# POOL's embedding gathers tied in eight steps to PE's pair products two tiles back (DLRM tower, one core)

## The chip, the cores and the metric

The kernel runs on one core of a Trainium2 chip. The core has a matrix engine (TensorE, PE in the profile; PEld is its weight load), a vector engine (VectorE, DVE), an activation engine (ScalarE, ACT), GpSimd (POOL) and a DMA-issuing engine (SyncE, SP). Each works through its own queue of instructions in order and waits for the others by semaphores. The metric is the time of one execution on the device in microseconds (us), as the median of several runs.

## What is computed

For each of 2048 samples 50 rows of 16 numbers are looked up, one in each of 50 tables. The dot products of all 1225 pairs of rows, together with 16 dense features, go through three layers.

```python
e = jnp.stack([tbl_0[ids[:, 0]], ..., tbl_49[ids[:, 49]]], axis=1)   # 2048 x 50 x 16
gram = jnp.einsum('bid,bjd->bij', e, e)
z = gram[:, _I_IDX, _J_IDX]                    # the pairs i < j
h = jnp.concatenate([z, dense_ctx], axis=1)
h = jnp.maximum(h @ W_top1 + b_top1, 0.0)      # 1241 -> 512
h = jnp.maximum(h @ W_top2 + b_top2, 0.0)      # 512 -> 256
y = h @ W_top3                                 # 256 -> 1
```

29 of the tables are small (1000 or 1250 rows), 21 are big (12500 or 125000 rows).

## The kernel before

The samples are worked in 16 tiles of 128, four of which are a chunk. Small and big tables go different ways.

**Small tables.** DVE compares the row numbers of a chunk with a counter (L389) and so makes one-hot matrices; PE multiplies them with the tables, which it holds in SBUF (L564); ACT copies the result out (L705), DVE picks the right one of two rows (L407), ACT moves it into place (L717). A chunk has 36 slices of such lookups (NSL), each 16 matmuls for a group of four tables; nine slices (PER_SLOT) are done in each tile's slot, for the chunk that follows. The lookups of chunk 0 come first of all, in a start of their own. After every slice PE adds one to the semaphore onehot_used, which starts at 6 (HOT_CREDIT).

**Big tables.** POOL gathers their rows from HBM: for each tile 21 indirect DMAs (L357), one for each table, of 128 rows of 16 numbers. They fill emb, which has room for four tiles (TPC), so that the gathers of tile t wait, from t = 4 on, until DVE has read tile t - 4 (emb_read). Beside this POOL issues six small DMAs at the end of the last tile (L377) and nothing else. Its queue is the plain order of tiles and tables.

**The pairs.** In the slot of tile t, DVE does the following in this order: four compares, set_out of the second half of tile t-1 (L478), the other compares, split_rows of tile t, which waits for the landing of the 21 gathers of t (L445 to L457), the transposes of t (L468), set_out of the first half of t, and the remainder of the products' split of t-2 (L428). set_out writes diag, the block-diagonal operand. PE does in its slot of tile t the pair products of tile t-1 in eight parts (dots, L582 and L583, four pairs of matmuls each), and between the parts the first layer of tile t-3 (L591) and the slices of lookups. At the end of each part of the products gram_done goes up by one; it starts at 16 (GRAM_CREDIT). ACT copies each part out (L689), SP packs the rows of the copy into z_both by DMA (L296), and ACT and DVE split z_both in two halves of less precision for the MLP (L736, L428), whose other layers are L614 and L622. In the last chunk there are no more lookups, and PE does the eight parts of a tile one behind the other.

Once in the kernel, in DVE's slot 0, the remainder of W_top1 is made in one long instruction (L535).

Of the kernel before, what the change touches and what calls it, by code (L numbers as in the profile page):

```python
# [40 lines left out]
TPC = 4  # L41
# [17 lines left out]
NS, NB = len(SMALL), len(BIG)  # L59
# [10 lines left out]
NSL = SOFF[NG]  # L70
# [35 lines left out]
PER_SLOT = NSL // TPC  # L106
# [29 lines left out]
GRAM_CREDIT = 16  # L136
# [3 lines left out]
HOT_CREDIT = RING  # L140
Z_CREDIT = 2
OH_CREDIT = 1


def columns_of(half):
# [4 lines left out]
def tables_of(q):  # L150
    return range(q * GRP, min(NS, (q + 1) * GRP))


def build(nc, small, big, ids_small, ids_sample, ids_big, dense, w1, b1, w2, b2, w3, y):
    ctx = ExitStack()
    with ctx:
        def sb(name, shape, dt):
            return ctx.enter_context(nc.sbuf_tensor(name, shape, dt))

        def sem(name):  # L160
            return ctx.enter_context(nc.semaphore(name))
# [16 lines left out]
        gidx = sb("gidx", [128, NTILES, NB], I32)  # L178
        emb = sb("emb", [128, TPC, NB, DIM], F32)
# [42 lines left out]
        gathered = [sem(f"gathered{t}") for t in range(TPC)]  # L222
# [3 lines left out]
        onehot_used = sem("onehot_used")  # L226
# [7 lines left out]
        gram_done = sem("gram_done")  # L234
# [14 lines left out]
        def piece_of(piece, t, h):  # L249

            r0, nr, c0, ncol, p0, k0 = piece
            return (z[p0:p0 + nr, t % 2, k0:k0 + ncol, h * HB:(h + 1) * HB],
                    gram[r0:r0 + nr, h, c0 * HB:(c0 + ncol) * HB].rearrange("p (j b) -> p j b", b=HB))
# [95 lines left out]

        @block.gpsimd  # L350
        def _(pool):
            def gathers(t):
                if t >= TPC:

                    pool.wait_ge(emb_read, t + 1 - TPC)
                for f in range(NB):
                    pool.indirect_dma_start(  # L357
                        emb[:, t % TPC, f, :], None, big[f],
                        bass.IndirectOffsetOnAxis(ap=gidx[:, t, f:f + 1], axis=0)).then_inc(gathered[t % TPC], 16)

            for s in range(len(SMALL_SIZES)):
                k = SMALL_SIZES[s] // TP // PR
                last = nc.gpsimd.iota(rows[0:TP, s, 0:k], [[1, k]], base=0, channel_multiplier=k,
                                      allow_small_or_imprecise_dtypes=True)
            last.then_inc(rows_made, 1)
            pool.wait_ge(gidx_first, 16)
            gathers(0)
            pool.wait_ge(gidx_rest, 16)
            for t in range(1, NTILES):
                gathers(t)  # L370

            pool.wait_ge(z_split, NTILES - 2 + Z_CREDIT)
            for h in range(2):
                pool.wait_ge(gram_copied, 8 * (NTILES - 1) + 4 * h + 4 + EVAC_CREDIT)
                for piece in PIECES[-POOL_PIECES:]:
                    out, src = piece_of(piece, TPC - 1, h)
                    pool.dma_start(out, src).then_inc(pool_packed[h], 16)  # L377

        @block.vector
        def _(dve):  # L380
# [12 lines left out]
            def pick(n, q):  # L393

                if q == 0:
                    dve.wait_ge(odd_made, n + 1)
                dve.wait_ge(looked_ready, n * NG + (q + 1 + OH_CREDIT))
                cnt = len(tables_of(q))
# [151 lines left out]
        def _(pe):  # L550
            def look_up(n, q, k, banks=(look_ps,)):

                if k == 0 and q + 1 >= len(banks):

                    pe.wait_ge(looked_ready, n * NG + (q + 1 - len(banks) + OH_CREDIT))
                pe.wait_ge(onehot_ready, n * NSL + (SOFF[q] + k + 1))
# [122 lines left out]
        def _(act):  # L679
# [105 lines left out]
            act.sem_inc(mlp_copied, MLPE_CREDIT)  # L785
            act.sem_inc(looked_ready, OH_CREDIT)
            for i in range(2):
# [107 lines left out]
```

## Time and profile before

| | us |
|---|---|
| median of 3 runs | 506.92 |
| lowest, highest | 506.69, 508.84 |
| the profiled execution | 508.45 |
| its span, first to last instruction | 506.5 |
| busy: PE, PEld, DVE | 357.8, 340.3, 269.5 |
| busy: ACT, POOL | 214.5, 361.1 |

The profile is of one execution, and its span is 1.95 us shorter than that execution's own time. Busy times are sums over an engine's instructions; what an engine waits for is in the rows of the groups, behind the second bar, with what released it. "issue" as a releaser means that nothing that the profile shows was waited for. The mean granted clock of TensorE was 0.848 of full speed.

### The profile page before, as it was taken

Reading aid. Unit: us, or ns where it says so; the run is one execution under the profiler, and the core shown is the slowest. Engines: PE = TensorE matmul, PEld = TensorE weight load, DVE = VectorE, ACT = ScalarE, POOL = GpSimd, SP = SyncE. Lnnn points to the kernel's source line nnn. Section 1 sums busy time; section 2 is a strip of 40 time slices with the busy share of each in tenths; the row PEclk is TensorE's granted clock in tenths of the full one; section 3 lists DMA queues with packets and bytes.
Section 4 is the critical chain, followed back from the end, with each engine's and each line's share of the span. In section 5 each row is a group of like instructions: output and inputs, shape, how many; then the busy total and the mean of one; then the engine's idle time right before and its main releaser. Section 6 shows DMA issues by size and latency. Waiting matters only on the chain.

```text
span 506.5 us, 13720 instructions
## 1 busy us (share of the span) xinstructions
PE 357.8 (71%) x5652; PEld 340.3 (67%) x5652; DVE 269.5 (53%) x482; ACT 214.5 (42%) x358; POOL 361.1 (71%) x348
## 2 busy tenths in 40 slices
PE   0676657469493969859594959778498919385787
PEld 0575556469393968749494959667498818385787
DVE  5698999380935747191937557280716052433310
ACT  2347234426282353616482443526293425252521
POOL 6777887787777878777777778787777777774110
PEclk9779678869797897959896998979599978778799
DMA  6964223322423241422424231212122212221110
GB/s 213 408 223 132 53 69 82 100 64 37 117 39 84 50 93 22 92 61 36 109 52 106 41 80 26 53 12 43 27 35 37 40 29 35 35 33 36 25 33 3
DMA packets 63128, 36.23 MB, mean 72 GB/s; under 512 B 52143, under 2 KB 58717, under 8 KB 62941
## 3 DMA queue, kind: packets, MB, share of 16 engines
q1 hardware_dynamic: 51804, 32.36, 21.9%
q0 software_dynamic: 10944, 2.81, 7.3%
q8 instruction: 47, 0.77, 0.7%
q10 hardware_dynamic: 320, 0.18, 0.1%
q14 instruction: 13, 0.10, 0.1%
HBM read 24.26 MB, written 0.13 MB: 48 GB/s over the span
## 4 chain that ended last, share of the span: by engine, by line
POOL 70%; issue 21%; PE 4%; SPq 2%; DMA 1%; DVE 1%; ACT 1%
POOL emb L357 70%; PE mlp_ps L591 2%; SPq L296 2%; DMA gidx<-ids_big 1%; PE mlp_ps L622 0%; DMA emb<-tbl,gidx 0%; PE gram_ps L582 0%; PE gram_ps L583 0%; DMA z_both<-gram 0%; PE mlp_ps L614 0%; DVE turned L468 0%; ACT gram L689 0%; DVE diag L478 0%; ACT h L752 0%; ACT y_sb L759 0%
## 5 line engine op out<-in xcount | busy, mean ns | idle before, releaser
L357 POOL DMA_INDIRECT emb<-tbl,gidx x336 | 357.1, 1063 | 105.0 <-issue 102.1
L582 PE MATMUL gram_ps<-diag,turned 128*128 128x200 f16 x512 | 112.7, 275 | 99.6 <-DVE diag L478 96.9
L689 ACT ACTIVATE gram<-gram_ps 50x784 f32<-50x784 f32 x128 | 102.8, 814 | 171.7 <-PE gram_ps L583 170.1
L591 PE MATMUL mlp_ps<-z_both,w_sb 127*128 127x128 f16 (+1 forms) x2244 | 140.6, 227 | 1.5 <-ACT y_sb L759 0.6
L591 PEld LDWEIGHTS mlp_ps<-z_both,w_sb 127*128 127x128 f16 x2244 | 134.2, 104 | 5.5 <-DVE z_both L428 3.7
L582 PEld LDWEIGHTS gram_ps<-diag,turned 128*128 128x128 f16 x512 | 55.3, 108 | 105.5 <-issue 57.8
L389 DVE TENSOR_SCALAR onehot<-ids_bc,rows 125x2048 f16<-125x2048 f16 (+1 forms) x144 | 94.6, 699 | 36.9 <-PE look_ps L564 33.0
L583 PE MATMUL gram_ps<-diag,turned 128*128 128x200 f16 x512 | 112.0, 274 | 0.0
L564 PE MATMUL look_ps<-parts,onehot 125*128 125x64 f16 x1836 | 74.9, 202 | 38.6 <-DVE onehot L389 24.6
L564 PEld LDWEIGHTS look_ps<-parts,onehot 125*128 125x128 f16 x1836 | 69.4, 104 | 42.3 <-issue 27.6
L445 DVE TENSOR_SCALAR split<-emb 128x160 f16<-128x160 f32 (+1 forms) x32 | 7.2, 274 | 142.6 <-DMA emb<-tbl,gidx 142.6
L583 PEld LDWEIGHTS gram_ps<-diag,turned 128*128 128x128 f16 x512 | 55.5, 108 | 1.6
L478 DVE COPY diag<-turned 32x400 uint32<-32x400 uint32 x128 | 51.2, 400 | 2.7
L468 DVE STREAM_TRANSPOSE turned<-split 128x800 uint32<-128x800 uint32 x32 | 51.0, 1676 | 0.6
L428 DVE SCALAR_TENSOR_TENSOR z_both<-z_both 127x1408 f16<-127x1408 f32 (+1 forms) x17 | 26.4, 1552 | 27.6 <-ACT z_both L736 27.2
L705 ACT ACTIVATE looked<-look_ps 128x1024 f16<-128x1024 f32 (+1 forms) x28 | 26.7, 952 | 28.8 <-PE look_ps L564 26.5
L746 ACT ACTIVATE h<-mlp_ps,b_sb 128x128 f32<-128x128 f32 x64 | 20.0, 364 | 43.4 <-PE mlp_ps L591 43.4
L614 PE MATMUL mlp_ps<-h,w_sb 128*128 128x128 f32 x256 | 32.0, 278 | 0.0
L614 PEld LDWEIGHTS mlp_ps<-h,w_sb 128*128 128x128 f32 x256 | 30.0, 192 | 0.0
L736 ACT ACTIVATE z_both<-z_both 127x1408 f16<-127x1408 f32 (+1 forms) x17 | 22.2, 1308 | 14.3 <-issue 13.0
L717 ACT ACTIVATE split<-looked 128x256 f16<-128x256 f16 (+1 forms) x60 | 21.5, 427 | 0.0
L407 DVE COPY_PREDICATED looked<-odd,looked 128x128 uint32<-128x128 int32 (+1 forms) x60 | 14.4, 287 | 2.0 <-ACT looked L705 2.0
(31 smaller groups left out, 110.8 us busy)
## 6 DMA issues: line engine op xcount, KB each, us to landing
ids_bc<-ids_dram SPq DMA_DIRECT2D x28, 512.0 KB
emb<-tbl,gidx POOLq DMA_INDIRECT x336
z_both<-gram SPq DMA_DIRECT2D x32, 121.0 KB
z_both<-gram SPq DMA_DIRECT2D x32, 90.8 KB
z_both<-w SPq DMA_DIRECT2D x1, 2816.0 KB
z_both<-gram SPq DMA_DIRECT2D x154, 6.2 KB
z_both<-gram SPq DMA_DIRECT2D x32, 60.5 KB
gram<-small SPq DMA_DIRECT2D x2, 512.0 KB, 4.9
```

The lines of the kernel that those rows point to most:

```text
L357: pool.indirect_dma_start(emb[:, t % TPC, f, :], None, big[f], bass.IndirectOffsetOnAxis(ap=gidx[:, t, f:f + 1], axis=0)).then_inc(gathere ...
L389: nc.vector.tensor_scalar(onehot[0:TP, (SOFF[q] + k) % RING, 0:cnt, :], ids_bc[0:TP, q % IDS_BUFS, 0:cnt, :], rows[0:TP, size, k:k + 1], N ...
L428: nc.vector.scalar_tensor_tensor(z_parts[0:KP, t % 2, 1, :, b], z[0:KP, t % 2, :, b], ZSCALE, z_parts[0:KP, t % 2, 0, :, b], ALU.mult, ALU ...
L468: nc.vector.transpose(out, src[:, :, w0:w0 + WORDS]).then_inc(turned_ready, 1)
L478: last = nc.vector.tensor_copy(diag[p, h, :, r, :].bitcast(U32), turned[p, t % 2, h * HALF * NF:(h + 1) * HALF * NF].bitcast(U32) .rearran ...
L564: last = nc.tensor.matmul(banks[q % len(banks)][:, j % GRP // 2, at:at + width], onehot[0:TP, (SOFF[q] + k) % RING, j % GRP, t * TILE:(t + ...
L582: nc.tensor.matmul(o, turned[:, t % 2, b * NF:b * NF + 128], moving, start=True, stop=False)
L583: last = nc.tensor.matmul(o, turned2[:, t % 2, b * NF:b * NF + 128], moving, start=False, stop=True)
L591: return nc.tensor.matmul(mlp_ps[n // 2][:, n % 2, columns], w1_sb[0:KP, k, w, n * 128:(n + 1) * 128], z_parts[0:KP, t % 2, x, k, columns] ...
L614: last = nc.tensor.matmul(mlp_ps[0][:, o, :], w2_sb[:, n, o * 128:(o + 1) * 128], h1[:, n, :], start=(n == 0 and o == 0), stop=(n == N1 - ...
L689: nc.scalar.activation(out, src, ACT.Copy, scale=1.0 / (SCALE * SCALE)).then_inc(gram_copied, 1)
L705: nc.scalar.activation(out, src, ACT.Copy).then_inc(looked_ready, 1)
```

## The change

POOL's 21 gathers of a tile are cut into eight steps of 2, 3, 2, 3, 3, 2, 3 and 3 gathers. Tile 0 has no new wait. In tile 1 step g waits until PE has finished all 36 slices of chunk 0 and g slices of chunk 1. From tile 2 on step g waits until PE has finished g of the eight parts of the pair products of tile t - 2 (and with them all tiles before). The old wait on emb_read stays.

```diff
+STEPS = 8
+LAG = 2
+
+def gathers_of(g):
+
+    return range(g * NB // STEPS, (g + 1) * NB // STEPS)
...
+            def may_gather(t, g):
+
+                if t == 0:
+                    return
+                if t < LAG:
+                    pool.wait_ge(onehot_used, NSL + (g * PER_SLOT // STEPS + HOT_CREDIT))
+                else:
+                    pool.wait_ge(gram_done, 8 * (t - LAG) + g + GRAM_CREDIT)
+
             def gathers(t):
                 if t >= TPC:
 
                     pool.wait_ge(emb_read, t + 1 - TPC)
-                for f in range(NB):
-                    pool.indirect_dma_start(
-                        emb[:, t % TPC, f, :], None, big[f],
-                        bass.IndirectOffsetOnAxis(ap=gidx[:, t, f:f + 1], axis=0)).then_inc(gathered[t % TPC], 16)
+                for g in range(STEPS):
+                    may_gather(t, g)
+                    for f in gathers_of(g):
+                        pool.indirect_dma_start(
+                            emb[:, t % TPC, f, :], None, big[f],
+                            bass.IndirectOffsetOnAxis(ap=gidx[:, t, f:f + 1], axis=0)).then_inc(gathered[t % TPC], 16)
```

No instruction changes its place on its engine. On POOL at the step from tile 0 to tile 1 (tbl_46 is the last big table, tbl_0 the first) the program before has:

```order
L357 DMA emb<-tbl_45,gidx 128x16
L357 DMA emb<-tbl_46,gidx 128x16
L357 DMA emb<-tbl_0,gidx 128x16 [waits gidx_rest]
L357 DMA emb<-tbl_2,gidx 128x16
L357 DMA emb<-tbl_4,gidx 128x16
L357 DMA emb<-tbl_9,gidx 128x16
```

and the changed one at the same place:

```order
L377 DMA emb<-tbl_45,gidx 128x16
L377 DMA emb<-tbl_46,gidx 128x16
L377 DMA emb<-tbl_0,gidx 128x16 [waits onehot_used,gidx_rest]
L377 DMA emb<-tbl_2,gidx 128x16
L377 DMA emb<-tbl_4,gidx 128x16 [waits onehot_used]
L377 DMA emb<-tbl_9,gidx 128x16
```

The gathers stand as they did; the first of a step has a wait more. On POOL at the step from tile 3 to tile 4 the changed program has:

```order
L377 DMA emb<-tbl_46,gidx 128x16
L377 DMA emb<-tbl_0,gidx 128x16 [waits gram_done,emb_read]
L377 DMA emb<-tbl_2,gidx 128x16
L377 DMA emb<-tbl_4,gidx 128x16 [waits gram_done]
L377 DMA emb<-tbl_9,gidx 128x16
L377 DMA emb<-tbl_10,gidx 128x16
L377 DMA emb<-tbl_12,gidx 128x16 [waits gram_done]
```

There the first gather had the wait on emb_read before, and has two waits now.

## Rows read from the trace of the kernel before

**Rows 1.** The page: shares of the chain that ended last, and POOL's largest group.

```profile
POOL 70%; issue 21%; PE 4%; SPq 2%; DMA 1%; DVE 1%; ACT 1%
...
L357 POOL DMA_INDIRECT emb<-tbl,gidx x336 | 357.1, 1063 | 105.0 <-issue 102.1
```

**Rows 2.** Timeline, POOL's first and last gather: start us, us, engine, line [idle before].

```profile
3.96 1.16 POOL L357 DMA_INDIRECT emb<-tbl,gidx  x1 [2.89 <-DMA gidx<-ids_big]
...
462.25 0.94 POOL L357 DMA_INDIRECT emb<-tbl,gidx  x1 [0.31 <-issue]
```

**Rows 3.** Waits of all engines: total us, times, longest.

```profile
ACT gram L689 <- PE gram_ps L583: 170.1, 71, 11.5
DVE split L445 <- DMA emb<-tbl,gidx: 142.6, 14, 17.2
...
PE gram_ps L582 <- DVE diag L478: 96.9, 16, 10.2
```

**Rows 4.** Timeline of POOL, tile 0's last gather to tile 1, and tile 2's first.

```profile
33.23 1.42 POOL L357 DMA_INDIRECT emb<-tbl,gidx  x1 [0.30 <-issue]
34.95 1.02 POOL L357 DMA_INDIRECT emb<-tbl,gidx  x1 [0.30 <-issue]
36.28 1.43 POOL L357 DMA_INDIRECT emb<-tbl,gidx  x1 [0.30 <-issue]
38.02 1.02 POOL L357 DMA_INDIRECT emb<-tbl,gidx  x1 [0.30 <-issue]
...
49.07 1.02 POOL L357 DMA_INDIRECT emb<-tbl,gidx  x1 [0.31 <-issue]
...
68.34 1.01 POOL L357 DMA_INDIRECT emb<-tbl,gidx  x1 [0.31 <-issue]
```

**Rows 5.** Line 357 from 49.05 to 463.5 us: duration ns min/median/max; idle before it.

```profile
L357 POOL DMA_INDIRECT emb<-tbl,gidx x305: 940/945/5690, 49.1 to 462.2; - x153
...
  issue: 92.9, 305
```

**Rows 6.** Timeline of PE from 38 to 60 us: lookup matmuls.

```profile
44.09 0.81 PE L564 MATMUL gram_ps<-parts,onehot 125*128 125x64 f16 x12 [0.31 <-DVE onehot L389]
48.10 3.16 PE L564 MATMUL look_ps<-parts,onehot 125*128 125x64 f16 x64 [3.20 <-DVE onehot L389]
52.46 3.50 PE L564 MATMUL look_ps<-parts,onehot 125*128 125x64 f16 x64 [1.20 <-ACT looked L705]
57.08 0.64 PE L564 MATMUL look_ps<-parts,onehot 125*128 125x64 f16 x16 [1.12 <-ACT looked L705]
```

**Rows 7.** Timeline, two stretched gathers, each with the DVE instruction beside it.

```profile
59.94 6.01 DVE L535 SCALAR_TENSOR_TENSOR w_sb<-z_both,w_sb 127x5632 f16<-127x5632 f32 x1
...
61.08 5.69 POOL L357 DMA_INDIRECT emb<-tbl,gidx  x1 [0.30 <-issue]
...
105.09 1.62 DVE L428 SCALAR_TENSOR_TENSOR z_both<-z_both 127x1408 f16<-127x1408 f32 x1
...
105.18 2.35 POOL L357 DMA_INDIRECT emb<-tbl,gidx  x1 [0.30 <-issue]
```

**Rows 8.** Timeline of DVE: split_rows of tiles 1, 2 and 15.

```profile
76.17 0.40 DVE L445 TENSOR_SCALAR split<-emb 128x160 f16<-128x160 f32 x2
...
98.67 0.44 DVE L445 TENSOR_SCALAR split<-emb 128x160 f16<-128x160 f32 x2 [7.82 <-DMA emb<-tbl,gidx]
...
464.56 0.42 DVE L445 TENSOR_SCALAR split<-emb 128x160 f16<-128x160 f32 x2 [17.19 <-DMA emb<-tbl,gidx]
```

**Rows 9.** Timeline: ends of parts 1, 7 (tile 0), 2, 7 (tile 6); tile 8's steps 2, 7.

```profile
60.98 0.37 PE L583 MATMUL gram_ps<-diag,turned 128*128 128x200 f16 x1
...
76.49 0.25 PE L583 MATMUL gram_ps<-diag,turned 128*128 128x200 f16 x1
...
226.54 0.25 PE L583 MATMUL gram_ps<-diag,turned 128*128 128x200 f16 x1
...
245.81 0.95 POOL L357 DMA_INDIRECT emb<-tbl,gidx  x1 [0.30 <-issue]
...
238.36 0.25 PE L583 MATMUL gram_ps<-diag,turned 128*128 128x200 f16 x1
...
262.97 0.94 POOL L357 DMA_INDIRECT emb<-tbl,gidx  x1 [0.30 <-issue]
```

**Rows 10.** Timeline of POOL: the first gathers of tiles 4, 7, 8 and 14.

```profile
126.02 0.94 POOL L357 DMA_INDIRECT emb<-tbl,gidx  x1 [0.30 <-issue]
...
212.30 0.94 POOL L357 DMA_INDIRECT emb<-tbl,gidx  x1 [0.30 <-issue]
...
239.50 0.94 POOL L357 DMA_INDIRECT emb<-tbl,gidx  x1 [0.30 <-issue]
...
409.78 0.94 POOL L357 DMA_INDIRECT emb<-tbl,gidx  x1 [0.30 <-issue]
```

## The prediction

> **What bounds the kernel now.** I read the chain of waits first. It puts 70% of the span on POOL's gathers and 21% on "issue", which here is the gap between two gathers [rows 1]. The grouped lines say the same from the engine's side: 336 gathers, 357.1 us busy, and 102.1 us of gaps that nothing shown ends [rows 1]. The gathers run back to back from 3.96 us to the last start at 462.25 us, whose work ends at 463.19 us; the only wait that POOL has before the last one is 2.9 us for the row numbers [rows 2]. So POOL needs 459.2 us for its 336 gathers and never stands still. The list of waits shows who pays: DVE waited 142.6 us for gathered rows, PE 96.9 us for DVE's diag, and ACT 170.1 us for PE [rows 3]. Those are the idle times of engines that follow POOL. Behind the last gather comes a fixed tail: DVE reads the rows at 464.56 us, then transposes, pair products, packing and MLP follow, and the span ends at 506.5 us [rows 2, 8]. Any us that POOL loses after its first gather is added to the time, unless the gathers behind it become cheaper.
>
> A gather has a shortest form: 0.94 us and a gap of 0.30 to 0.31 us, so a pitch of 1.25 us [rows 4, 5]. 336 of these would be 420 us; the measured 459.2 us hold 39 us of stretching. The stretched ones lie beside DVE work: 5.69 us beside the w1 remainder (L535, 59.94 to 65.95 us), and 2.35 us beside the 1.62 us of L428 at 105 us [rows 7].
>
> **The change part by part.** Nothing is removed or reordered: the same 336 gathers in the same order on POOL. Added are 120 waits, eight in each of tiles 1 to 15. POOL works through its queue in order, so all later gathers are queued behind a waiting one, and DVE's split of that tile and everything after it wait for those. The three parts are tile 1's first steps, the steps from tile 2 on, and the price of a wait that is already met.
>
> Tile 1, step 0. Before, tile 1's first gather starts at 34.95 us [rows 4]. Now it needs all 36 lookup slices of chunk 0. PE's last twelve matmuls of these start at 44.09 us and end at 44.90 us [rows 6]. So POOL is idle from 34.65 us to about 45.0 us, and step 0's two gathers (1.25 us each) are done at about 47.5 us.
>
> Tile 1, step 1. It needs one slice of chunk 1 more. Those start on PE at 48.10 us, because PE waits there 3.20 us for DVE; 16 of the 64 matmuls that take 3.16 us are one slice, so it is done at about 49.0 us [rows 6]. The third gather of tile 1 starts at about 49.1 us instead of 38.02 us [rows 4]. The steps 2 to 7 need 2 to 7 slices. PE has nine by 57.72 us, at under 1.4 us a slice with its waits, and POOL takes 2.7 to 4 us a step, so they wait for nothing more [rows 6].
>
> What the pause costs. At 49.07 us POOL before starts the eleventh gather of tile 1, and POOL after starts the third: it is eight gathers behind [rows 4]. From 49.07 us to 463.19 us 305 gathers took 414.1 us, which with the gap after the last is 1.359 us each [rows 5]. 8 x 1.359 = 10.9 us. The bounds: at the shortest pitch 8 x 1.25 = 10.0 us; at tile 1's own pitch, (68.34 - 34.95) / 21 = 1.59 us, 12.7 us [rows 4, 5]. I take the mean, since the eight end up in a stretch that holds as much DVE work as any other. One gain lies in this sum already: the ten gathers from 34.95 to 49.07 us took 14.12 us, 1.6 us more than at 1.25 us, and eight of them leave the start's DVE work. A smaller one may come on top: DVE's compares run there without a gather beside them. No row shows such a compare; between nothing and half a us I take nothing, and keep the half for the low end.
>
> A rule to weigh on this. The 5.69 us gather started at 61.08 us and ended 0.8 us after L535 did, so it stood still while L535 ran [rows 7]. The Trainium skill (SBUF — State Buffer, section "Summary: rules for kernel authors") says that when VectorE and GpSimd run together in the conflicting forms, the second to issue fully blocks until the first is done. The trace agrees for this pair. By that rule the late gathers would meet L535 just the same, since POOL is gathering at 60 us in either kernel, so the sum stays.
>
> What does tile 1's delay do to DVE? Before, DVE read tile 1 only at 76.17 us, without waiting for it [rows 8]. After, tile 1's last gather starts about eight gathers late, at 78.6 us, and with 0.94 us of work and 1.4 us to land (last gather done at 463.19 us, DVE at 464.56 us) DVE starts at 81.0 us [rows 2, 8]. So DVE's and PE's work on tile 1 comes 4.8 us late, less than POOL's 11. For tile 2 DVE waited 7.8 us before; it will wait about 14. Nothing is won back there, since POOL sets the pace from then on.
>
> Steps of tile 2 and later. Step g needs g eighths of the products of tile t-2. For tile 2, step 1 needs products that ended at 61.35 us, and step 7 some that ended at 76.74 us; its gathers would start after 79.8 us [rows 9]. For tile 8, with one of the smallest margins of the later tiles, step 2 needed an eighth that ended at 226.79 us and starts at 245.81 us: 19 us in hand; step 7 had 24.4 us [rows 9]. PE's products of t-2 follow the landing of tile t-2, which comes one whole tile of gathers before tile t starts, so both ends shift together. These waits are met each time, and cost 0 us of standing still.
>
> A met wait. The order of the program puts each wait on a gather, with no instruction of its own shown. Before, tiles 4 to 15 have such a wait (emb_read) on their first gather, and the gap ahead of it is 0.30 or 0.31 us, as everywhere (four of the twelve stand in [rows 10]). So 107 single waits cost 0. At 13 places a gather now has two waits, which no gather of before has; their price lies between 0 and one more gap, 0.30 us each, or 3.9 us. I take 0, as the one-wait rows are nearest, and keep 3.9 us for the high end.
>
> **The sum.** 10.9 + 0 + 0 = 10.9 us on the profiled execution of 508.45 us gives 519.35 us. The tail behind the last gather, 45.3 us to the end of the execution, stays. The profiled execution is 1.5 us above the median of the runs shown (506.92 us); on that median the sum is 517.8 us, and that is my number.
>
> **The rivals.**
>
> A, the stretching shrinks and the kernel is not slower. Mechanism: which DVE work a gather meets depends on the phase between the two engines, and the pause shifts the phase. The pitch of a tile does vary: tile 7 took 239.50 - 212.30 = 27.2 us, while tiles 2 to 13 took (409.78 - 68.34) / 12 = 28.45 us on average [rows 4, 10]. If all twelve came down to 27.2 us, 15.0 us would go, and the time is 506.92 + 10.9 - 15.0 = 502.8 us. It decides from 0.9 us a tile on. Against it: from tile 2 on DVE waits for the landing, so the phase is set anew by POOL in each tile, before as after. The rule of the skill named above would allow either sign. I give faster 3% and within half a per cent 2%.
>
> B, the steps bite in the steady state. If the products of t-2 came later than I read, for instance because DVE's second half (set_out) stood behind the wait for tile t-1, then POOL would stop in each tile. For: this is a loop, PE waits for DVE, DVE for POOL, POOL now for PE. Against: DVE issues the second half of tile t-2 ahead of its wait for tile t-1, and the margin is 19 us at tile 8. Were the margin gone and each of 14 tiles 2 us late, it is 517.8 + 28 = 546 us. 4%.
>
> C, the waits have a price. 13 double waits at 0.30 us give 521.7 us, 10%; if all 120 waits cost a gap it is 517.8 + 36 = 554 us, 1%, since twelve rows speak against it.
>
> D, the change does not hold POOL at 34.65 us, because the slices of chunk 0 are done or the count is met early. Then the time stays at 506.9 us. Against: the start value of the semaphore is 6 and the wait is for 42, that is all 36. 1%, and it goes to "same".
>
> **How the numbers follow.** The forecast of 10.0 to 12.7 us has 79%, C's double waits 10%, B 4%, C's full price 1%, A 5%, D 1%. The range: below, 506.7 us (the lowest run) + 10.0 - 0.5, and some 2 us for the phase of the stretching, gives 514; above, 508.8 us (the highest run) + 12.7 us, and part of the double waits, gives 523. This kernel's measurement can tell 0.5%, 2.5 us, from no change. Faster 3%, within 0.5% 3%, slower 94%.
>
> **What the profile after would show.** Right: POOL has one idle stretch of about 10.3 us that ends at PE's L564 near 45 us and one of about 1.4 us near 49 us, and no other before the end of the gathers; tile 2's first gather starts near 79.8 us; the last gather ends near 474 us; the mean pitch from 49 us on is 1.36 us. Wrong: idle stretches of POOL released by the products (B), gaps of more than 0.31 us at the steps (C), a mean pitch below 1.33 us (A), or a first gather of tile 1 before 44 us (D).

## The result and the profile after

The changed kernel takes 518.62 us (median of 10 runs, 516.24 to 521.39), the kernel before 508.06 us (median of 10 runs). The ratio is 1.0208, 95% interval 1.0176 to 1.0240, or 10.6 us more (8.9 to 12.2). The forecast was 10.9 us more, 517.8 us, range 514.0 to 523.0.

The profiled execution took 520.76 us, span 518.8 us. POOL's waits in it (total us, times, longest):

```profile
POOL emb L377 <- issue: 98.4, 323, 0.3
...
POOL emb L377 <- PE gram_ps L584: 12.8, 1, 12.8
...
POOL emb L377 <- PE look_ps L584: 2.2, 4, 1.3
POOL emb L377 <- PE gram_ps L603: 2.1, 7, 0.3
```

One long wait stands there, for a lookup (L584), and a second of 1.3 us. Seven waits are put down to the pair products (L603), none over 0.3 us, and 2.1 us in all is the ordinary gap seven times. So the 112 waits on products in tiles 2 to 15 never held POOL.

The page's chain of waits is no guide here. It gives POOL 43% of the span where it gave 70% before:

```profile
POOL 43%; issue 18%; PE 16%; DVE 12%; DMA 6%; SPq 3%; ACT 1%; DVEq 0%; ACTq 0%; POOLq 0%
```

The run below that keeps only the 112 waits that are always met shows 43% as well, at the time of the kernel before. So a share that moves to PE and DVE means here that the chain followed waits that cost nothing, and not that PE or DVE came to bound the kernel.

The timelines of POOL and PE at the start answer to [rows 4] and [rows 6]:

```profile
46.00 0.94 POOL L377 DMA_INDIRECT emb<-tbl,gidx  x1 [12.75 <-PE gram_ps L584]
47.25 1.13 POOL L377 DMA_INDIRECT emb<-tbl,gidx  x1 [0.30 <-issue]
49.69 1.38 POOL L377 DMA_INDIRECT emb<-tbl,gidx  x1 [1.31 <-PE look_ps L584]
```

```profile
44.41 0.82 PE L584 MATMUL gram_ps<-parts,onehot 125*128 125x64 f16 x12 [0.32 <-DVE onehot L409]
48.41 3.33 PE L584 MATMUL look_ps<-parts,onehot 125*128 125x64 f16 x64 [3.18 <-DVE onehot L409]
```

PE's last lookup of chunk 0 ends at 45.23 us, and POOL's gather starts at 46.00 us, 0.77 us later. This gather has two waits, for the lookups and for its row numbers. The third gather of tile 1 starts at 49.69 us, where before the eleventh and the twelfth stood at 49.07 and 50.40 us: POOL is eight and a half gathers behind.

The end of the gathers, beside [rows 2] and [rows 8], and the stretched gather, beside [rows 7]:

```profile
60.62 6.02 DVE L555 SCALAR_TENSOR_TENSOR w_sb<-z_both,w_sb 127x5632 f16<-127x5632 f32 x1
...
60.94 6.51 POOL L377 DMA_INDIRECT emb<-tbl,gidx  x1 [0.30 <-issue]
...
476.84 0.94 POOL L377 DMA_INDIRECT emb<-tbl,gidx  x1 [0.30 <-issue]
...
479.19 0.42 DVE L465 TENSOR_SCALAR split<-emb 128x160 f16<-128x160 f32 x2 [17.21 <-DMA emb<-tbl,gidx]
```

The last gather ends at 477.78 us, 14.6 us after that of before. The tail behind it is 41.0 us long against 43.3 us, so the two profiled spans are 12.3 us apart; the medians say 10.6 us. The short tail is not the work of the pause: the run with tile 1's waits alone has 43.1 us, and one without any pause (L428 in four pieces) 40.9 us.

Those who follow POOL wait longer, as before in the same order (beside [rows 3]):

```profile
ACT gram L709 <- PE gram_ps L603: 184.0, 70, 15.4
DVE split L465 <- DMA emb<-tbl,gidx: 156.2, 15, 17.3
PE gram_ps L602 <- DVE diag L498: 109.0, 16, 13.1
```

DVE's wait grew by 13.6 us, PE's by 12.1 us and ACT's by 13.9 us. POOL's 13.5 us of extra idle time come back nearly whole in each.

### The profile page after: what moved, and what is told of

It reads as the page before. It is cut to its first block, busy times and chain, and to the rows that moved or that the text cites. A ratio compares the mean times of both kernels' runs of the same rounds, so it can differ in the third digit from the quotient of the medians.

```text
span 518.8 us, 13733 instructions
## 1 busy us (share of the span) xinstructions
PE 359.5 (69%) x5652; PEld 340.5 (66%) x5652; DVE 268.0 (52%) x482; ACT 215.2 (41%) x358; POOL 362.3 (70%) x348
## 4 chain that ended last, share of the span: by engine, by line
POOL 43%; issue 18%; PE 16%; DVE 12%; DMA 6%; SPq 3%; ACT 1%; DVEq 0%; ACTq 0%; POOLq 0%
POOL emb L377 43%; PE mlp_ps L611 8%; DVE onehot L409 3%; DMA emb<-tbl,gidx 3%; PE look_ps L584 3%; DVE turned L488 2%; DMA odd<-ids_sample 2%; PE gram_ps L602 2%; PE gram_ps L603 2%; SPq L305 2%; DVE z_both L448 2%; DVE diag L498 1%; DVE w_sb L555 1%; DVE split L465 1%; DMA gram<-ids_small 1%
## 5 line engine op out<-in xcount | busy, mean ns | idle before, releaser
L602 PE MATMUL gram_ps<-diag,turned 128*128 128x200 f16 x512 | 116.1, 280 | 111.0 <-DVE diag L498 109.0
L602 PEld LDWEIGHTS gram_ps<-diag,turned 128*128 128x128 f16 x512 | 56.2, 110 | 117.9 <-issue 60.9
L603 PE MATMUL gram_ps<-diag,turned 128*128 128x200 f16 x512 | 115.5, 279 | 0.0
L584 PE MATMUL look_ps<-parts,onehot 125*128 125x64 f16 x1836 | 73.3, 200 | 37.0 <-DVE onehot L409 23.3
L584 PEld LDWEIGHTS look_ps<-parts,onehot 125*128 125x128 f16 x1836 | 67.7, 103 | 40.9 <-issue 24.9
L603 PEld LDWEIGHTS gram_ps<-diag,turned 128*128 128x128 f16 x512 | 56.3, 110 | 1.9
L498 DVE COPY diag<-turned 32x400 uint32<-32x400 uint32 x128 | 50.1, 392 | 2.7
L737 ACT ACTIVATE split<-looked 128x256 f16<-128x256 f16 (+1 forms) x60 | 21.5, 426 | 0.0
```

The source lines that it names most:

```text
L498: last = nc.vector.tensor_copy(diag[p, h, :, r, :].bitcast(U32), turned[p, t % 2, h * HALF * NF:(h + 1) * HALF * NF].bitcast(U32) .rearran ...
L584: last = nc.tensor.matmul(banks[q % len(banks)][:, j % GRP // 2, at:at + width], onehot[0:TP, (SOFF[q] + k) % RING, j % GRP, t * TILE:(t + ...
L602: nc.tensor.matmul(o, turned[:, t % 2, b * NF:b * NF + 128], moving, start=True, stop=False)
L603: last = nc.tensor.matmul(o, turned2[:, t % 2, b * NF:b * NF + 128], moving, start=False, stop=True)
```

## The experiments

Theory P: all of the cost is the one pause ahead of tile 1, and what it costs is the number of gathers missed times their pitch. The rivals are a price of the other waits (W), work won back or lost beside the pause (D), and a cost that has to do with the gathers' meeting DVE's work (S against T). The letters are those of the expectations, and not those of the rivals in the prediction. In the expectations "now" and "over the change" mean the changed kernel. Each ratio is to executions of the kernel before made beside that run, and a cost in us below is worked out from the ratio; the plain medians give up to 2 us more or less.

**Tile 1's waits alone.**

```diff
-
-                if t == 0:
-                    return
-                if t < LAG:
+                if t == 1:
                     pool.wait_ge(onehot_used, NSL + (g * PER_SLOT // STEPS + HOT_CREDIT))
-                else:
-                    pool.wait_ge(gram_done, 8 * (t - LAG) + g + GRAM_CREDIT)
```

> Only the eight waits of tile 1 are kept; the waits on the pair products from tile 2 on are gone. Theory P (the whole cost is POOL's one pause ahead of tile 1, about 11 us, and met waits are free): the same as the change with all its waits, ratio to before 1.018 to 1.024, POOL idle 12 to 13 us ahead of tile 1 and 1.3 us ahead of its third gather. Rival W (the waits from tile 2 on, met or not, and the 13 double waits take part of it): ratio 1.00 to 1.015.

Measured: 519.12 us, ratio 1.0229 (1.0179 to 1.0280). That is 11.6 us (9.1 to 14.2), and POOL idled 11.7 us and 1.3 us. It is the whole cost: the interval holds the change's 10.6 us.

**The waits from tile 2 on alone.**

```diff
-
-                if t == 0:
-                    return
-                if t < LAG:
-                    pool.wait_ge(onehot_used, NSL + (g * PER_SLOT // STEPS + HOT_CREDIT))
-                else:
+                if t >= LAG:
                     pool.wait_ge(gram_done, 8 * (t - LAG) + g + GRAM_CREDIT)
```

> Only the waits on the pair products from tile 2 on are kept (112 waits); tile 1 starts freely as before. Theory P: no change, ratio 0.998 to 1.003, and the gap ahead of each gather stays 0.30 to 0.31 us. Rival W: slower by up to 13 x 0.30 = 3.9 us (ratio 1.008), or by more if the steps of tiles 2 and 3 stop POOL, since without the pause tile 2's step 1 has only about 10 us in hand.

Measured: 506.89 us, ratio 1.0008 (0.9974 to 1.0041). POOL's waits:

```profile
POOL emb L372 <- issue: 97.8, 321, 0.3
...
POOL emb L372 <- PE gram_ps L598: 4.3, 14, 0.3
```

The shares of its chain:

```profile
POOL 43%; PE 20%; issue 18%; DVE 9%; DMA 6%; SPq 2%; ACT 1%; DVEq 0%; POOLq 0%; ACTq 0%
```

112 met waits cost nothing that can be measured, twelve double ones among them, and each gap is still 0.3 us. W is out: its 3.9 us would be 1.0077, and one more gap for each of the twelve 1.0071, both above the interval.

**The pause doubled.** One wait on tile 1's first gather, for nine slices of chunk 1 as well.

```diff
-
-                if t == 0:
-                    return
-                if t < LAG:
-                    pool.wait_ge(onehot_used, NSL + (g * PER_SLOT // STEPS + HOT_CREDIT))
-                else:
-                    pool.wait_ge(gram_done, 8 * (t - LAG) + g + GRAM_CREDIT)
+                if t == 1 and g == 0:
+                    pool.wait_ge(onehot_used, NSL + (PER_SLOT + HOT_CREDIT))
```

> One wait alone: tile 1's first gather waits for all 36 slices of chunk 0 and for nine of chunk 1, which end near 58 us. Theory P: at 58.5 us the kernel before starts its 18th gather of tile 1, so POOL is 17 to 18 gathers behind, times 1.36 us = 23 to 25 us, ratio 1.045 to 1.05. Rival D (DVE and PE win some of the pause back, as the start's work runs without gathers beside it): the second half of the pause costs less than the first, ratio 1.03 to 1.04.

Measured: 529.75 us, ratio 1.0425 (1.0368 to 1.0481), 21.5 us.

```profile
58.24 1.05 POOL L372 DMA_INDIRECT emb<-tbl,gidx  x1 [24.52 <-PE look_ps L579]
```

An idle time of 24.5 us costs 21.5 us: a little under what P had (1.045 to 1.05) and a little over what D had (1.03 to 1.04). The 17 gathers missed by then are worth 21.3 us at the shortest pitch of 1.25 us, and 23.1 us at the mean of 1.36 us; the interval (18.7 to 24.4 us) holds both, and it reaches into both theories, so this run alone does not part them. In the trace the last gather ends 22.5 us after that of before.

**A pause at another place.** Tile 2's first gather waits for all products of tile 0; no other new wait.

```diff
-
-                if t == 0:
-                    return
-                if t < LAG:
-                    pool.wait_ge(onehot_used, NSL + (g * PER_SLOT // STEPS + HOT_CREDIT))
-                else:
-                    pool.wait_ge(gram_done, 8 * (t - LAG) + g + GRAM_CREDIT)
+                if t == 2 and g == 0:
+                    pool.wait_ge(gram_done, 8 + GRAM_CREDIT)
```

> One wait alone, at another place: tile 2's first gather waits until PE has finished all eight parts of tile 0's products, near 78 us; the kernel before starts that gather at 68.3 us. Theory P: only the length of the pause counts, 10 to 11 us with eight gathers missed, ratio 1.020 to 1.024. Rival D (the pause costs less where DVE is not yet waiting for POOL): DVE waited 7.8 us for tile 2 in the kernel before, so a pause here would cost the same, but one at tile 1 less; then this run is clearly slower than the change's 1.021, at 1.025 or more.

Measured: 517.70 us, ratio 1.0201 (1.0148 to 1.0255), 10.2 us.

```profile
78.14 0.25 PE L598 MATMUL gram_ps<-diag,turned 128*128 128x200 f16 x1
...
78.66 0.94 POOL L372 DMA_INDIRECT emb<-tbl,gidx  x1 [11.65 <-PE gram_ps L598]
```

The kernel before starts its eighth gather of tile 2 at that time, so seven are missed. The cost is that of the change to within some 3 us. That DVE was late for tile 1 and waiting for tile 2 makes no difference that can be measured: D wanted 1.025 or more, which is the very end of the interval, and the ratio itself lies below the change's 1.021. So D is not borne out, though these runs can't exclude an effect of 2 or 3 us.

POOL starts here 0.27 us after PE's last matmul (78.39 us), and not 0.77 us. This gather has one wait, tile 1's first has two. The same 0.27 us stand ahead of every gather that PE's products released in the next run, and 0.77 or 0.78 us ahead of tile 1's first gather in each run where it waited for the lookups. So the half us more goes with a second wait behind one that is not met; no run takes that second wait away.

**A lag of one tile.** The change with the products of t-1, which takes the margin away.

```diff
-
-                if t == 0:
-                    return
-                if t < LAG:
+                if t == 1:
                     pool.wait_ge(onehot_used, NSL + (g * PER_SLOT // STEPS + HOT_CREDIT))
-                else:
-                    pool.wait_ge(gram_done, 8 * (t - LAG) + g + GRAM_CREDIT)
+                if t >= 2:
+                    pool.wait_ge(gram_done, 8 * (t - 1) + g + GRAM_CREDIT)
```

> The change with the lag of one tile in the place of two: step g of tile t waits for g parts of the products of tile t-1. It makes the waits bite. In the changed kernel's trace the steps have 20 to 30 us in hand and a tile's pitch is 28.4 us, so step 1 would come 8 us too early and step 7 about 1 us. Theory M (the steps follow the parts as PE does them, so only the last one sets the pace): landing of tile t-1, about 24 us to the end of the seventh part, 4.1 us for three gathers and 1.4 us to land, 29.5 to 30 us a tile, 1 to 1.6 us more than now in each of 13 tiles: 13 to 21 us over the change, ratio 1.045 to 1.06. Rival N (each tile loses the whole 8 us of its first step): 100 us, ratio 1.2.

Measured: 604.83 us, ratio 1.1926 (1.1871 to 1.1980), 83.4 us over the change in the two profiled spans (602.2 and 518.8 us). My theory M is wrong and N near. POOL's waits, and its timeline at tile 9:

```profile
POOL emb L374 <- PE gram_ps L600: 103.0, 28, 8.0
```

```profile
296.07 1.06 POOL L374 DMA_INDIRECT emb<-tbl,gidx  x1 [7.08 <-PE gram_ps L600]
297.44 1.06 POOL L374 DMA_INDIRECT emb<-tbl,gidx  x1 [0.30 <-issue]
298.80 1.02 POOL L374 DMA_INDIRECT emb<-tbl,gidx  x1 [0.30 <-issue]
300.43 0.94 POOL L374 DMA_INDIRECT emb<-tbl,gidx  x1 [0.61 <-PE gram_ps L600]
```

Step 1 idles about 7 us in each tile (6.7 to 8.0), and behind it the steps hardly wait: 19 gathers at 1.3 us last longer than PE's parts, so the loss of the first step is never made up. M took the last part as the one that sets the pace; the first does. 103 us of waits less 28 gaps of 0.3 us are 94.6 us, and the gathers gave back 11.1 us, since their stretching fell from 42.0 to 30.9 us: 83.5 us, near the measured difference (a shorter pause at tile 1 and a longer tail, each about 1 us, cancel). Rival B of the prediction is thus real where the margin is gone, and the lag of two tiles is what kept it away.

**DVE's long instructions in pieces.** The kernel before, with no new wait. I summed over a trace what each gather took over 0.94 us, its stretching, and put it down to the DVE instruction that it overlapped most. Before: 40.9 us in all, 14.2 beside the compares (L389), 13.3 beside L428, 4.8 beside L535.

```diff
-                nc.vector.scalar_tensor_tensor(z_parts[0:KP, t % 2, 1, :, b], z[0:KP, t % 2, :, b], ZSCALE,
-                                               z_parts[0:KP, t % 2, 0, :, b], ALU.mult, ALU.subtract)\
-                    .then_inc(z_split, 1)
+                for i in range(2):
+                    k = slice(i * ST // 2, (i + 1) * ST // 2)
+                    last = nc.vector.scalar_tensor_tensor(z_parts[0:KP, t % 2, 1, k, b], z[0:KP, t % 2, k, b], ZSCALE,
+                                                          z_parts[0:KP, t % 2, 0, k, b], ALU.mult, ALU.subtract)
+                last.then_inc(z_split, 1)
...
-                    nc.vector.scalar_tensor_tensor(w1_sb[0:KP, :, 1, :], w1_f32[0:KP], WSCALE, w1_sb[0:KP, :, 0, :],
-                                                   ALU.mult, ALU.subtract).then_inc(w1_lo, 1)
+                    for i in range(ST):
+                        last = nc.vector.scalar_tensor_tensor(w1_sb[0:KP, i, 1, :], w1_f32[0:KP, i], WSCALE,
+                                                              w1_sb[0:KP, i, 0, :], ALU.mult, ALU.subtract)
+                    last.then_inc(w1_lo, 1)
```

> The kernel before with two DVE instructions cut up and nothing else: the remainder of the products' split (L428, 1.62 us each) in two, that of W_top1 (L535, 6.01 us) in eleven. In the trace of before 13.3 us of the gathers' stretching lies beside L428 and 4.8 us beside L535. Theory S (a gather stands still until the DVE instruction ends, and can slip in where one ends): half of the first and nearly all of the second go, 6 to 11 us less, ratio 0.98 to 0.988. Rival T (DVE holds the gather off over the whole stretch of work, whatever the cuts): no change, 0.998 to 1.002.

Measured: 499.56 us, ratio 0.9841 (0.9806 to 0.9875).

With four pieces (the 2 of the first loop is a 4):

> As the run before, with L428 in four pieces. Theory S: a gather waits for a quarter of the instruction, some 10 of the 13.3 us go, ratio 0.973 to 0.984. Rival T: no change, or slower by the fixed cost of 48 more DVE instructions, which DVE has the idle time for.

Measured: 493.39 us, ratio 0.9733 (0.9697 to 0.9768). The page's group for the gathers in the kernel before was 357.1 us with a mean of 1063 ns [rows 1]; here it is:

```profile
L357 POOL DMA_INDIRECT emb<-tbl,gidx x336 | 343.2, 1022 | 104.9 <-issue 102.1 <-DMA gidx<-ids_big 2.8
```

13.9 us less gathering and 13.6 us less time: the stretching is on the path us for us. Beside L428 the stretching fell from 13.3 to 4.7 us (two pieces) and to between 2 and 3 us (four), beside L535 to nearly nothing. Theory S holds for these two instructions.

**The change on that kernel.** The diff of the change, on the kernel with four and eleven pieces.

> The change (all its waits) put on the kernel with DVE's remainders in pieces (L428 in four, L535 in eleven). There the gathers run at a mean pitch of 1.31 us from 49 us on. Theory P (the pause costs eight to nine gathers at whatever the pitch is): 10.5 to 12 us over that kernel's 493.4 us, ratio to before 0.993 to 0.997. Rival C (part of the change's 10.6 us came from the gathers meeting the long DVE instructions at a worse phase): the cost falls to 8 us or less, ratio under 0.99.

Measured: 506.39 us, ratio 0.9967 (0.9941 to 0.9994). Against 0.9733 of the kernel without the waits that is 0.0234, 11.9 us, with some 2 us of doubt. POOL idled 11.7 and 1.3 us. C, 8 us or less, is out: with DVE's long instructions cut the pause costs as much as with them whole.

**The compares in pieces as well.**

```diff
-                nc.vector.tensor_scalar(onehot[0:TP, (SOFF[q] + k) % RING, 0:cnt, :],
-                                        ids_bc[0:TP, q % IDS_BUFS, 0:cnt, :],
-                                        rows[0:TP, size, k:k + 1], None, ALU.is_equal).then_inc(onehot_ready, 1)
+                for i in range(2):
+                    c = slice(i * CHUNK // 2, (i + 1) * CHUNK // 2)
+                    last = nc.vector.tensor_scalar(onehot[0:TP, (SOFF[q] + k) % RING, 0:cnt, c],
+                                                   ids_bc[0:TP, q % IDS_BUFS, 0:cnt, c],
+                                                   rows[0:TP, size, k:k + 1], None, ALU.is_equal)
+                last.then_inc(onehot_ready, 1)
```

> The kernel with pieces 4 and 11, and each of DVE's 144 compares (L389, 0.74 us) in two halves of 256 columns as well; no new waits. In the trace without this 18.9 us of the gathers' stretching lies beside the compares, 72 gathers with 0.26 us each. Theory S (a gather stands still until the DVE instruction beside it ends): a third to a half of it goes, 5 to 9 us, ratio to before 0.955 to 0.965. Rival T (below some size the pieces no longer let a gather in, or the stretching follows DVE's busy time): no gain over 0.973, or a loss, since DVE gets longer by 144 fixed costs.

Measured: 504.75 us, ratio 0.9927 (0.9905 to 0.9950), slower than without this cut. In four pieces:

> As the run before with each compare in four. Theory S: a little more goes, ratio 0.95 to 0.965. Rival T: the fixed cost of 432 more instructions makes DVE the slower one in the start and in the slots, ratio above that with two halves.

Measured: 480.78 us, ratio 0.9464 (0.9430 to 0.9498), the fastest kernel of the study. T had the loss with halves and S, nearly, the gain with quarters (0.95 to 0.965); neither theory had both. The two groups of gathers, halves first:

```profile
L357 POOL DMA_INDIRECT emb<-tbl,gidx x336 | 354.3, 1054 | 104.9 <-issue 102.1 <-DMA gidx<-ids_big 2.8
```

```profile
L357 POOL DMA_INDIRECT emb<-tbl,gidx x336 | 329.8, 982 | 104.9 <-issue 102.2 <-DMA gidx<-ids_big 2.7
```

Against the 343.2 us without this cut POOL's gathers take 11.1 us more and the kernel 9.9 us more with halves, and 13.4 and 13.7 us less with quarters. Taken DVE instruction by instruction, the stretching beside the compares is 19 us whole, 27 us in halves and 4 us in quarters. The timeline of the kernel with halves has a gather that stood still over several instructions:

```profile
41.62 3.34 POOL L357 DMA_INDIRECT emb<-tbl,gidx  x1 [0.30 <-issue]
```

```profile
42.30 3.24 DVE L391 TENSOR_SCALAR onehot<-ids_bc,rows 125x1024 f16<-125x1024 f16 x10
```

Each of those ten takes about 0.48 us and starts before the last is over (ten in 3.24 us), and the gather did not end until they were nearly over. With quarters, of about 0.34 us each, no gather is over 1.65 us in this run. That is not what quarters give always; see the last run. Why they are so much the better here, these runs don't tell.

**The change on the kernel with quarters.** There DVE's start is longer; over the whole kernel the compares take 167.4 us in the place of 95.0 us with four and eleven pieces alone.

> The change (all its waits) on the kernel with every compare in four pieces. In that kernel's trace DVE's longer start moves the end of chunk 0's lookups from 44.9 us to 59.1 us, while tile 0's gathers are done at 31.1 us, earlier than before. Theory P (the wait costs the time from the end of tile 0's gathers to that point, with the 0.7 us of release and the wait for the first slice of chunk 1): POOL idle about 28.5 us and then 1 to 3 us, 22 to 23 gathers behind at 1.28 us each, 29 us; the time is about 510 us, ratio to before 1.00 to 1.008. Rival F (the change costs its 10.6 us on any kernel of this shape): 491 us, ratio 0.967.

Measured: 506.68 us, ratio 0.9962 (0.9931 to 0.9994). Against 0.9464 that is 0.0498, 25.3 us.

```profile
57.81 0.95 POOL L377 DMA_INDIRECT emb<-tbl,gidx  x1 [25.05 <-PE gram_ps L591]
59.06 0.94 POOL L377 DMA_INDIRECT emb<-tbl,gidx  x1 [0.30 <-issue]
60.81 0.95 POOL L377 DMA_INDIRECT emb<-tbl,gidx  x1 [0.81 <-PE look_ps L591]
```

The same edit costs 10.6 us on one kernel and 25 us on another, because the gate's other side comes later there. F (10.6 us anywhere) is out. My 29 us was 4 us too much: chunk 0's lookups ended at 57.03 us in the place of 59.11 us, and 21 gathers were missed, not 22 to 23. The start may have run 2 us faster because no gathers stood beside it; that rests on one pair of traces.

**Quarters behind the start only.** The compares of chunk 0 whole.

```diff
-                for i in range(4):
-                    c = slice(i * CHUNK // 4, (i + 1) * CHUNK // 4)
+                m = 1 if isinstance(n, int) and n == 0 else 4
+                for i in range(m):
+                    c = slice(i * CHUNK // m, (i + 1) * CHUNK // m)
```

> The kernel with pieces 4 and 11 and the compares in four pieces, but the 36 compares of chunk 0, in the start, whole; no new waits. Theory S (each gather loses what stands beside it, wherever that is): the start is stretched again as before, tiles 0 and 1 take 58.8 us of POOL in the place of 54.6 us, so 4 us more than with all compares in four, ratio 0.953 to 0.957. Rival H (the gain comes from DVE being late in the start, so that its later work spreads evenly): most of the gain is lost, ratio above 0.965.

Measured: 484.79 us, ratio 0.9555 (0.9478 to 0.9632), 4.6 us over the kernel with quarters everywhere, as S had it; H's 0.965 lies outside the interval. The late start of DVE is not what brings the gain. But one gather, behind the start, stands still beside a run of twelve quarters:

```profile
83.18 3.23 DVE L392 TENSOR_SCALAR onehot<-ids_bc,rows 125x512 f16<-125x512 f16 x12
...
83.52 3.34 POOL L357 DMA_INDIRECT emb<-tbl,gidx  x1 [0.30 <-issue]
```

So quarters too can hold a gather off over a whole stretch of work, as T had it; it happens once here. The kernel with halves has one such gather of 3.34 us and one of 2.75 us.

## Why the prediction was right, point by point

**What bounds the kernel.** Right, and shown from both sides: time taken from POOL is lost (the runs with pauses), time given to POOL is won us for us (13.9 us less gathering, 13.6 us less time).

**Tile 1, steps 0 and 1.** Right in place and mechanism. Forecast: idle until 45.0 us, 10.3 us long, then 1.4 us ending near 49.1 us. Measured: 12.75 us and 1.31 us, third gather at 49.69 us. The 12.75 us hold three things that the sum had not: tile 0's gathers were done 1.4 us sooner in this execution (33.25 us, against 34.65 us), PE's last lookup ended 0.3 us later, and the release from PE's last matmul to POOL's gather took 0.77 us, which I had at 0.1 us. Half a us of that goes with the gather's second wait, as the run with the pause at tile 2 shows beside it. I had put a double wait at 0 to 0.30 us and counted this place among the met ones. The twelve met double waits cost nothing.

**Eight gathers behind.** It was eight and a half, for those 0.6 us.

**The price of a missed gather.** I took the mean pitch, 1.36 us, and kept 1.25 us as the lower end. For the change, 8.5 x 1.36 = 11.6 us and 8.5 x 1.25 = 10.6 us, and the measured 10.6 us lies on the second. The other pauses don't bear that out:

| pause | gathers missed | at 1.25 us | measured, us |
|---|---|---|---|
| the change | 8.5 | 10.6 | 10.6 |
| tile 1's waits alone | 8.2 | 10.2 | 11.6 |
| doubled | 16.8 | 21.0 | 21.5 |
| at tile 2 | 7.0 | 8.8 | 10.2 |
| on four and eleven pieces | 8.6 | 10.8 | 11.9 |
| on quarters | 20.9 | 26.1 | 25.3 |

Together they are 91.1 us for 70 gathers, 1.30 us each, between the two prices, and each interval alone holds both. The traces say it another way. The end of the last gather moves by POOL's extra idle time and by the change in the stretching:

| | extra idle, us | stretching, us | last gather ends, us |
|---|---|---|---|
| before | 0 | 40.9 | 463.2 |
| the change | 13.5 | 42.0 | 477.8 |
| tile 1's waits alone | 12.4 | 40.5 | 475.3 |
| waits from tile 2 on | 0 | 42.8 | 465.2 |
| doubled | 24.2 | 39.3 | 485.7 |
| at tile 2 | 11.4 | 39.6 | 473.2 |

The stretching differs by nearly 2 us between the two runs without a pause, and whether a pause saves 1 or 2 us of it can't be read from single traces. In the profiled changed kernel the mean pitch from the third gather of tile 1 on was 1.37 us, so the sign that I named for rival A, under 1.33 us, did not show. That the forecast of 10.9 us lies 0.3 us from the median is in part luck: it had half a gather too few, and the executions of the changed kernel lie up to 5 us apart, while the two prices are 1 us apart.

**DVE's half us.** The compares beside the pause were no faster (median 740 ns against 737 ns before, same stretch). Right to take nothing there.

**DVE on tile 1.** Forecast 81.0 us, measured:

```profile
85.14 0.42 DVE L465 TENSOR_SCALAR split<-emb 128x160 f16<-128x160 f32 x2 [8.22 <-DMA emb<-tbl,gidx]
```

Tile 1's last gather ended at 81.46 us, not 79.5 us, and landed 3.7 us later, not 1.4 us. It hung on nothing: DVE still waited for tile 2, 12.3 us where I had about 14.

**The later signs.** Tile 2's first gather started at 81.77 us, not near 79.8 us, and the last gather ended at 477.78 us, not near 474 us. Of these 3.8 us the two waits at tile 1 explain 0.6 us; the rest is more stretching behind them than in the trace of before.

**The steps from tile 2 on.** Right: zero. The smallest margin of all steps is 19.4 us in the changed kernel's trace, at tile 3. Without the pause, in the run with the waits from tile 2 on alone, it was 10.2 us, at tile 2. **Met waits.** Right: zero, double ones too (ratio 1.0008). **The tail.** Taken as fixed; 2.3 us shorter in the profiled execution, and between 40.9 and 43.4 us over all runs, with a pause or without.

**The rivals.** A: the stretching didn't shrink (42.0 us). B: not here, and real with a lag of one. C: no for met waits; the half us at tile 1's first gather is its only trace. D: no. The gather beside the long remainder stood still in the changed kernel too, 6.51 us until 0.8 us after that instruction's end. The Trainium skill (SBUF — State Buffer, "Summary: rules for kernel authors") says that in the conflicting forms the second to issue is fully blocked until the first ends, and the trace agrees for this pair. For compares that follow one another the rule does not give the time: gathers of 3.34 us outlasted several instructions of about 0.48 us (halves) and twelve of about 0.34 us (quarters); there the measurement decides. Whether a compare is in a conflicting form no trace shows.

## What to carry to other kernels

A gate on the engine that bounds the kernel costs about the time from when that engine would have come to it until it opens, which can be counted in instructions missed; a gate that is already met cost nothing in 112 cases, so look for the few that are not, mostly at the start where the gated engine runs ahead. A margin in a loop of engines is worth reading from the trace step by step, since the first step without margin (7 us here) is lost in every round. Where POOL's gathers set the time, count what they lose beside DVE's instructions: cutting those into small pieces made this kernel 5.4% faster, and the compares in quarters are 2.7% of it, but the compares in halves cost 2% against leaving them whole, so each size has to be measured.

## What I had not expected of the hardware

- DVE compares in two pieces (0.48 us each) stretched gathers more than compares in a single piece (0.74 us): 27 us in all against 19 us, with four pieces (0.34 us each) at 4 us, and yet one gather of the last run stood still over twelve such pieces. Open.
- From the end of PE's last matmul to the start of the waiting gather on POOL 0.27 us passed where the gather had one wait, and 0.77 us where it had a second one, already met. A gather with two met waits had the ordinary gap of 0.30 us.
- The time of a gather's landing varied: in the changed kernel DVE started 1.4 us after the end of a tile's last gather at the end of the kernel, and 3.7 us after it for tile 1.
